# Softmax denominators of an attention unit: two accumulating transfers and five GpSimd additions into one key tile, with a new order of the unit's work

### What is the reference?

```python
h = layernorm(x, g1, be1) * (1.0 + scale_msa) + shift_msa      # x: (8, 1024, 512) float32
qkv = (h @ Wqkv + bqkv).reshape(B, L, 3, H, HD)                # H = 16 heads, HD = 32
attn = softmax(einsum('blhd,bmhd->bhlm', q, k) * HD ** -0.5)   # over 1024 keys
out = einsum('bhlm,bmhd->blhd', attn, v).reshape(B, L, D)
x = x + gate_msa * (out @ Wproj + bproj)
...                                                            # MLP with exact GELU, then RMS norm
```

### What was edited?

In each unit two accumulating transfers add key tile 0 into 1 and 2 into 3, and GpSimd adds tiles 1, 3, 5, 6 and 7 into tile 4: 5 and 6 in the unit itself, 1, 3 and 7 in the next one. One group of matmuls with ones then gives the denominators. Key tiles 0 to 3 have buffers of their own, 4 to 7 go round through four. `ORDER` is new, and `POOL_ORDER` sets GpSimd's steps: a digit is an addition, A and B are the transfers, l the remainder for the projection, and a minus in front means the unit before. In stage 1 the second chunk of x is loaded ahead of the second halves of the raw weights, the norm's vectors are made ahead of all the features, ScalarE takes the square root first, and the maxima of unit 0 are sent ahead of the last two value stores. In the tail GpSimd does the last unit's three late additions ahead of the next remainder.

```diff
-    ORDER = ("smsmsmgsmwVVsmmmasssmVsmsmsmsmsDssmsmsmsmsmVmsm"
-             "ssmmsmsVtDrpnVVV!mssjmjmjsmjmjssmsjmjsmsjmjjmjj")
+    ORDER = ("mgsamsmsmVVwmsmssmmsmVsmmmsssmVssmmsmssmsmsVss"
+             "mmssVtDsr!psmVVnmmsmssmjsmjjjmssmjmmjsjjmmjjjsj")
+    POOL_ORDER = "-1-3A-7Bl56"
-    SUMMED = KT - 2
-    ROUND_TILES = (0, 1, 4)
-    BEFORE = {0: 1, 1: 4, 4: 0}
+    ROTATING = 4
+    PAIRS = {"A": (0, 1), "B": (2, 3)}
...
         def probs(u, kt):
-            if kt in ROUND_TILES:
-                return probs_round[(u + ROUND_TILES.index(kt)) % 3]
-            return probs_own[kt]
+            if kt < KT - ROTATING:
+                return probs_own[kt]
+            return probs_round[(u + kt) % ROTATING]
+        POOL_STEPS = [(what, POOL_ORDER[i - 1:i] == "-") for i, what in enumerate(POOL_ORDER)
+                      if what != "-"]
+        SUMS = ([int(w) for w, before in POOL_STEPS if w.isdigit() and not before]
+                + [int(w) for w, before in POOL_STEPS if w.isdigit() and before])
         def sums_done(u, kt):
-            return (SUMMED - 1) * u + max(kt, 1)
+            return len(SUMS) * u + SUMS.index(kt) + 1
...
# sp_stage1
+            sp.dma_start(x_bufs[1][:, :, :], x_chunk(1)).then_inc(a_x[1], 16)
             for k in range(KD):
                 sp.wait_ge(act_wsplit, k + 1)
                 sp.wait_ge(pool_wsplit, k + 1)
                 sp.dma_start(wqkv_raw[k][:, :],
                              t["Wqkv"][k * P:(k + 1) * P, RAW:2 * RAW]).then_inc(a_wraw[k], 16)
-            sp.dma_start(x_bufs[1][:, :, :], x_chunk(1)).then_inc(a_x[1], 16)
...
                     sp.dma_start(v_dram[b, at:at + P, :],
                                  v_out[n % 3][:, :]).then_inc(a_v[n % 3], 16)
+                    if c == NC - 1 and i == 1:
+                        send_max(sp, 0)
...
# pe_stage1
-            for f in range(2):
-                pe_features(pe, 0, f)
             pe_norm_vectors(pe, 0)
-            for f in range(2, KD):
+            for f in range(KD):
                 pe_features(pe, 0, f)
...
# act_stage1
+            act_sqrt(act, 0)
             act_norm_rows(act, 0, 0)
-            act_sqrt(act, 0)
             act_norm_rows(act, 0, 1)
-            for k in range(KD - 1):
+            for k in range(KD):
                 act_split_wqkv(act, 0, k)
-            act_feature(act, 0, 0)
-            act_split_wqkv(act, 0, KD - 1)
-            for f in range(1, KD):
+            for f in range(KD):
                 act_feature(act, 0, f)
...
         def sp_attention(sp):
-            send_max(sp, 0)
             sp.wait_ge(pe_proj1, NC * 12)
...
-        def pe_denominators(pe, u, n):
-            if n == 0:
-                if u - PROJ_LAG >= 0:
-                    pe.wait_ge(dve_gated, u - PROJ_LAG + 1)
-                elif u:
-                    pe.wait_ge(dve_attn, u)
-                pe.wait_ge(pool_sum, sums_done(u, SUMMED - 1))
-                term = probs(u, 0)
-            else:
-                pe.wait_ge(a_merge[u % 2], 16 * (u // 2 + 1))
-                term = probs(u, LAST)
+        def pe_denominators(pe, u):
+            if u - PROJ_LAG >= 0:
+                pe.wait_ge(dve_gated, u - PROJ_LAG + 1)
+            elif u:
+                pe.wait_ge(dve_attn, u)
+            pe.wait_ge(pool_sum, len(SUMS) * (u + 1))
             for h in range(GH):
-                i = pe.matmul(psum[h * HD:(h + 1) * HD, DEN_BANK, :], ones[:, :], term[:, h, :],
-                              start=n == 0, stop=n == 1)
+                i = pe.matmul(psum[h * HD:(h + 1) * HD, DEN_BANK, :], ones[:, :],
+                              probs(u, KT - ROTATING)[:, h, :], start=True, stop=True)
             i.then_inc(pe_den, 1)
...
         def act_wait_for_buffer(act, u, kt):
+            if kt >= KT - ROTATING:
+                before = KT - ROTATING + (kt + 1) % ROTATING
+                act.wait_ge(pe_pv, KT * (u - 1) + before + 1)
+                if before == KT - ROTATING:
+                    act.wait_ge(pe_den, u)
+                else:
+                    act.wait_ge(pool_sum, sums_done(u - 1, before))
+            else:
+                act.wait_ge(pe_pv, KT * (u - 1) + kt + 1)
+                if kt % 2:
+                    act.wait_ge(pool_sum, sums_done(u - 1, kt))
+                else:
+                    act.wait_ge(a_pair["AB"[kt // 2]], 16 * u)
...
-        def pool_merge(pool, u):
-            pool.wait_ge(act_exp, KT * (u + 1) * GH)
-            pool.wait_ge(pe_pv, KT * (u + 1))
-            pool.dma_start(out=probs(u, LAST)[:, :, :], in_=probs(u, SUMMED)[:, :, :],
-                           accum_op=ALU.add).then_inc(a_merge[u % 2], 16)
+        def pool_pair(pool, u, which):
+            of, to = PAIRS[which]
+            pool.wait_ge(act_exp, (u * KT + to + 1) * GH)
+            pool.wait_ge(pe_pv, KT * u + to + 1)
+            pool.dma_start(out=probs(u, to)[:, :, :], in_=probs(u, of)[:, :, :],
+                           accum_op=ALU.add).then_inc(a_pair[which], 16)
+        def pool_add(pool, u, kt):
+            total = probs(u, KT - ROTATING)
+            first = kt == SUMS[0]
+            if first:
+                pool.wait_ge(act_exp, (u * KT + KT - ROTATING + 1) * GH)
+                pool.wait_ge(pe_pv, KT * u + KT - ROTATING + 1)
+            else:
+                pool.wait_ge(pool_sum, sums_done(u, kt) - 1)
+            if kt < KT - ROTATING:
+                pool.wait_ge(a_pair["AB"[kt // 2]], 16 * (u + 1))
+            else:
+                pool.wait_ge(act_exp, (u * KT + kt + 1) * GH)
+            pool.tensor_tensor(total[:, :, :], total[:, :, :], probs(u, kt)[:, :, :],
+                               ALU.add).then_inc(pool_sum, 1)
...
             for u in range(NU):
-                if u:
-                    pool_merge(pool, u - 1)
-                total = probs(u, 0)
-                for kt in range(1, SUMMED):
-                    ...
+                for what, before in POOL_STEPS:
+                    v = u - before
+                    if v < 0:
+                        continue
+                    if what in PAIRS:
+                        pool_pair(pool, v, what)
+                    elif what == "l":
+                        if u - PROJ_LAG >= 0:
+                            pool_project(pool, u - PROJ_LAG)
                     else:
+                        pool_add(pool, v, int(what))
...
# pe_tail
-            pe_denominators(pe, NU - 1, 0)
             pe_project(pe, at + 1, tail_bank(at + 1))
-            pe_denominators(pe, NU - 1, 1)
+            pe_denominators(pe, NU - 1)
...
         def pool_tail(pool):
             pool_project(pool, TAIL[0])
-            pool_merge(pool, NU - 1)
+            for what, before in POOL_STEPS:
+                if before:
+                    pool_add(pool, NU - 1, int(what))
             for n in (1, 2, 3, 4):
                 pool_project(pool, TAIL[n])
```

More of the change, by code:

```diff
@@ L168, in build_block @@
         negmax_lo = early("negmax_lo", [GH * TT, P], fp32r)
-        probs_round = [early("probs_round0", [P, GH, CH])]
+        probs_own = [early("probs0", [P, GH, CH])]
         wproj_hi = wproj_region("wproj_hi", [P, KD, D], fp32r)
@@ L175, in build_block @@
         project_region = Region(top=True)
-        probs_round += [s2(f"probs_round{i}", [P, GH, CH]) for i in (1, 2)]
-        probs_own = {kt: s2(f"probs{kt}", [P, GH, CH]) for kt in range(KT)
-                     if kt not in ROUND_TILES}
+        probs_own += [s2(f"probs{kt}", [P, GH, CH]) for kt in range(1, KT - ROTATING)]
+        probs_round = [s2(f"probs_round{i}", [P, GH, CH]) for i in range(ROTATING)]
         k_stack.append(s2("k_stack1", [ROWS, GH, L], fp32r))
@@ L268, in build_block @@
         a_gated, a_g = sems("a_gated", 2), sems("a_g", 2)
-        a_merge = sems("a_merge", 2)
+        a_pair = {"A": sem("a_pair01"), "B": sem("a_pair23")}
         a_wr, act_w12, pool_w12 = sems("a_wr", 3), sem("act_w12"), sem("pool_w12")
@@ L421, in sp_early_load @@
             elif j == 4:
-                sp.dma_start(probs_round[0][:, :, :],
+                sp.dma_start(probs_own[0][:, :, :],
                              t["Wproj"].rearrange("(k p) n -> p k n", p=P)).then_inc(a_wproj, 16)
@@ L698, in act_stage1 @@
                     act.wait_ge(side_free, 16)
-                    act.activation(wproj_hi[:, :, :], probs_round[0][:, :, :],
+                    act.activation(wproj_hi[:, :, :], probs_own[0][:, :, :],
                                    ACT.Copy).then_inc(act_wprojhi, 1)
@@ L975, in dve_stage1 @@
                     dve.wait_ge(act_wprojhi, 1)
-                    dve.tensor_tensor(wproj_lo[:, :, :], probs_round[0][:, :, :],
+                    dve.tensor_tensor(wproj_lo[:, :, :], probs_own[0][:, :, :],
                                       wproj_hi[:, :, :].bitcast(fp32),
@@ L1161, in pe_attention @@
             for u in range(NU):
-                scores, values, dens, products = 0, 0, 0, 0
```

(41 more changed lines are left out.)

### What did one profiled run look like?

How to read it: one execution, slowest core, us unless ns; L and a number is a source line. 1 busy time by engine, 2 the same in 40 slices (tenths; PEclk the granted TensorE clock), 3 DMA queues, 4 the chain that set the end, 5 groups by cost and what they waited for, 6 DMA issues and landing times.

```text
span 3925.6 us, 50959 instructions
## 1 busy us (share of the span) xinstructions
PE 3862.8 (98%) x19147; PEld 2664.8 (68%) x19147; DVE 2442.4 (62%) x4023; ACT 1788.0 (46%) x3228; POOL 1985.7 (51%) x628
## 2 busy tenths in 40 slices
PE   8999999999999999999999999999999999999998
PEld 6787875445555555555555554788888888888887
DVE  4566557888888888888888884434433334344443
ACT  2222224666666666566666665433333333333333
POOL 1000005888888888889898989522222222222221
PEclk9999999999999999999999999999999999999999
DMA  6544464454445545554544454311111111111110
GB/s 223 189 178 170 183 212 110 107 119 111 107 112 119 121 95 123 114 117 100 129 111 110 107 124 108 107 36 43 35 43 41 48 47 57 43 35 43 36 43 22
DMA packets 194737, 390.78 MB, mean 100 GB/s; under 512 B 15492, under 2 KB 54468, under 8 KB 186300
## 3 DMA queue, kind: packets, MB, share of 16 engines
q1 hardware_dynamic: 185276, 320.41, 28.3%
q0 software_dynamic: 9216, 67.11, 8.3%
HBM read 201.77 MB, written 117.54 MB: 81 GB/s over the span
## 4 chain that ended last, share of the span: by engine, by line
PE 90%; DMA 5%; DVE 3%; POOL 1%; issue 1%; ACT 0%; SPq 0%; POOLq 0%; DVEq 0%; ACTq 0%
PE psum L1104 11%; PE psum L1118 11%; PE psum L594 11%; PE psum L473 10%; PE psum L474 10%; PE psum L475 10%; PE psum L1660 6%; PE psum L1658 6%; PE psum L1656 6%; PE psum L1151 4%; DMA probs<-probs 4%; PE psum L1137 3%; DVE max_part L924 1%; POOL probs_round L1360 1%; PE psum L527 1%
## 5 line engine op out<-in xcount | busy, mean ns | idle before, releaser
L924 DVE TENSOR_REDUCE max_part<-psum 128x1 f32<-128x512 f32 x2048 | 1291.5, 683 | 203.2 <-PE psum L594 195.1
L1360 POOL TENSOR_TENSOR probs_round<-probs_round,probs 128x2048 f32<-128x2048 f32 x192 | 880.2, 4585 | 20.2 <-POOL probs_round L1360 0.4
L1246 ACT ACTIVATE probs<-psum 128x512 f32<-128x512 f32 x1280 | 672.5, 602 | 435.4 <-PE psum L1104 431.5
L594 PE MATMUL psum<-k_stack,q_stack 96*128 96x512 f32 x2048 | 801.9, 408 | 2.9 <-DVE max_part L924 1.0
L1104 PE MATMUL psum<-q_stack,k_stack 98*128 98x512 f32 x2048 | 774.3, 409 | 5.4 <-DMA q_stack<-negmax_lo 3.7
L1820 DVE TENSOR_TENSOR g_parts<-g_full,g_parts 128x512 fp32r<-128x512 f32 x256 | 265.3, 1036 | 816.3 <-ACT g_parts L1714 816.3
L1360 POOL TENSOR_TENSOR probs_round<-probs_round,probs_round 128x2048 f32<-128x2048 f32 x128 | 589.1, 4602 | 124.8 <-ACT probs_round L1246 96.5
L1104 PEld LDWEIGHTS psum<-q_stack,k_stack 98*128 98x128 f32 x2048 | 382.4, 189 | 268.2 <-ACT probs L1246 94.1
L1710 ACT ACTIVATE g_full<-psum,cols 128x512 f32<-128x512 f32 x256 | 176.5, 689 | 816.8 <-PE psum L475 816.4
L1915 POOL TENSOR_TENSOR y_out<-y_out,rows 128x512 f32<-128x512 f32 x60 | 77.5, 1292 | 876.9 <-DVE y_out L1855 876.9
L594 PEld LDWEIGHTS psum<-k_stack,q_stack 96*128 96x128 f32 x2048 | 388.1, 189 | 162.7 <-DVE max_part L924 94.6
(11 more groups left out here) (178 smaller groups left out, 5027.1 us busy)
## 6 DMA issues: line engine op xcount, KB each, us to landing
qk_parts<-qk_out SPq DMA_DIRECT2D x128, 512.0 KB, 2.8
probs<-probs POOLq DMA_DIRECT2D x64, 1024.0 KB, 7.5
k_stack<-qk_parts SPq DMA_DIRECT2D x96, 512.0 KB, 6.8
q_stack<-qk_parts SPq DMA_DIRECT2D x192, 256.0 KB, 9.4
x_in<-in_x SPq DMA_DIRECT2D x16, 1024.0 KB, 5.4
v_rows<-v_out SPq DMA_DIRECT2D x64, 256.0 KB, 2.0
v_group<-v_rows SPq DMA_DIRECT2D x32, 512.0 KB, 15.1
gated_attention<-gated SPq DMA_DIRECT2D x64, 256.0 KB, 2.1
```

The costliest lines, as they stand in the source:

```text
L594: pe.matmul(psum[:, SMAX[at.turn % 3], :], q_stack[u % 3][0:PARTS, h, i * P:(i + 1) * P], k_stack[G % 2][0:PARTS, h, kh * CH:(kh + 1) * CH ...
L924: dve.reduce_max(max_part[:, n:n + 1], psum[:, SMAX[at.turn % 3], :], AX.X).then_inc(dve_smax, 1)
L1246: act.activation(probs(u, kt)[:, h, :], psum[:, ST[n % 3], :], ACT.Exp, scale=SCALE).then_inc(act_exp, 1)
L1360: pool.tensor_tensor(total[:, :, :], total[:, :, :], probs(u, kt)[:, :, :], ALU.add).then_inc(pool_sum, 1)
```

### What were the times without the change?

| what | value |
|---|---|
| median time | 3926.02 us |
| profiled execution: its own time, its span | 3927.36 us, 3925.6 us |
| TensorE matmul, share of the span | 98% (3862.8 us) |
| GpSimd, VectorE, ScalarE busy, share of the span | 51%, 62%, 46% |
| stretch 1200 to 2000 us (attention): TensorE, GpSimd, VectorE, ScalarE busy | 794.8, 707.8, 673.3, 497.7 us of 800 |
| one unit, from its values of key tile 6 of the unit before (1499.50 us) to the next such (1527.60 us) | 28.10 us |
| TensorE idle before the first score, until the row of maxima has landed | 3.74 us |
| TensorE idle before L1137, until the accumulating transfer has landed, 700 to 2500 us | 11.9 us in 10 waits |
| TensorE idle before L1151, until GpSimd has made a remainder (L1330), 700 to 2500 us | 7.0 us in 3 waits, longest 6.0 |
| accumulating transfer (probs<-probs), 64 of 1024 KB, median from issue to landing | 7.5 us |
| GpSimd's remainder for the projection (L1330), one | 1.28 us |

### Faster or slower?

Run time stayed within half a per cent, down by 0.34%.

The kernel after takes 3912.62 us (median of seven runs, 3911.62 to 3913.89), against 3926.36 us before in the same runs: a ratio of 0.9966, with a 95% interval of 0.9956 to 0.9975. The profiled execution has a span of 3910.8 us, 14.8 us less than before.

What follows compares the result with a forecast made beforehand. The prediction took TensorE's instruction stream to bound the attention stage, GpSimd close behind: 3926 - 11 (later units) - 2 (first nine) - 3 (first score) - 2 (start) + 6 (tail) = 3914 us, range 3888 to 3934.

Steps and rivals of the forecast that it cites:

- The stream's pace: Attention stage: TensorE bounds a unit at 28.1 us; only its own instruction stream or a new wait can move the time.
- The size of a unit's gain: Attention units: 0.86 us saved, 0.33 given back, 0.25 for the lone transpose; TensorE's stream 0.28 us shorter, to 27.8 us.
- stalls through GpSimd's loop: Attention units: GpSimd's loop comes close to TensorE's 27.8 us, so with some stalls 0.2 us a unit is counted.
- The waits for the transfer: First nine attention units: TensorE's wait for the accumulating transfer goes, 2 us saved.
- the term for the later units: Attention stage: 0.2 us saved in each of 55 units, 11 us in all.
- The first units: First nine attention units: 2 us faster, as the wait for the transfer goes.
- GpSimd's loop of five additions and an issue: From one denominators group to the next: about 3.1 us waiting, five additions, one issue and gaps, about 27.6 us.
- Its way to a slower kernel: Attention units: GpSimd's loop runs past 28.1 us, 0.3 us a unit through later releases; 3940 us; slower has chance 0.20.
- Start and first score: Norm vectors ahead of features save 2 us at the start; earlier first maxima save 3 of 3.74 us idle before first score.
- The tail: End of attention: three additions, 14 us, ahead of the next projection's remainder, minus the work that covers it, cost 6 us.

### Why the total came out as forecast while its terms did not

The main cause of the measured gain is that each unit's second group of denominators is no longer there. TensorE's own instruction stream paces the later units (the 54 from the tenth on), and a group of eight small matmuls (for values or for denominators) costs that stream its full 0.86 us. Three measured kernels give the later unit's mean: 28.36 us before; 28.11 us in the kernel before with only the wait for the accumulating transfer taken away; 27.25 us with its second group of denominators left out too. The change arrives at 27.76 us. So 0.25 us a unit came from the waits, 0.86 us from the group, and the rest of the change, with its new order, gave back 0.51 us. Over 54 units that is 13.5 + 46.4 - 27.5 = 32.4 us (0.60 us a unit); the rest of the kernel took more than half of it back, and 14.8 us are left in the profiled spans.

- **The stream's pace (right).** The forecast said that TensorE's stream bounds a unit, and that held. With one of the five additions left out the later units stayed at 27.71 us, and with key tile 1's addition moved forward as well, which frees its buffer 4.6 us earlier, at 27.70 us: GpSimd paces the ordinary unit neither by its work nor by that release. The forecast's prices for a group (0.86 us) and for a cluster (0.33 us; a cluster is one or more groups with other matmuls on both sides), with the 0.235 us that both traces have from one other matmul to the next and 76 of these in a unit, make 28.1 us for ten groups in five clusters (28.13 measured) and 27.25 for nine in five (27.27). Nine in six clusters, with 0.12 us for the maxima's transpose, which now stands alone between two scores, make 27.70 (27.70). By this count 0.45 of the 0.51 us given back are the sixth cluster and the transpose, and the other 0.06 stalls in single units; that is worked out and not shown by a run of its own, as the order with one cluster fewer ran into waits for VectorE and took 29.08 us a unit. The Trainium skill's "TensorEngine Tiling (Array Packing)", section Key Properties, says that changing the tiling mode drains the engine. The trace agrees: its 0.33 us a cluster come where the 128*32 groups meet the 128-column matmuls ahead of them and behind; no run varied the mode alone.
- **The size of a unit's gain (wrong).** The forecast took 0.25 us for the lone transpose, where the trace after shows 0.12. So the stream gets 0.41 us shorter by the count and 0.44 measured (28.14 to 27.70), where 0.28 were forecast. It then kept 0.2 us, with 0.08 for stalls through GpSimd's loop. That part was near: the later units' mean lies 0.06 us above their ordinary unit (27.76 and 27.70), and with one addition left out and key tile 1 added earlier it does not (27.70 and 27.70).
- **The waits for the transfer (wrong place).** Before, TensorE waited 11.9 us in ten waits for the accumulating transfer; the forecast put their end into the first nine units, at 2 us. Nine of the ten stand in the later units, 1.0 to 1.4 us each; taking them away alone, with both groups kept, brought 12 us. With that, the term for the later units is 32 us (28.8 between the marks, where the last unit's new wait of 3.4 us for its maxima is taken off), where 11 were forecast.
- **The first units (wrong sign).** Forecast 2 us faster, measured 3.7 us slower (27.04 to 27.56 us a unit). A loop that the forecast did not draw paces them: three additions until key tile 1's buffer is free, ScalarE's exponentials of that tile, then TensorE's work up to the values of key tile 4. Leaving out an addition behind these three left the units at 27.58 us; adding key tile 1 second instead of third as well brought them to 26.94 us, where by the trace VectorE's maxima, 0.60 us each, slow TensorE. The forecast had put GpSimd's loop of five additions and an issue at about 27.6 us, above the 27.04 us that these units took before, so its own number spoke against a gain here. That it comes close to the 27.56 us measured is luck: with one of the five additions left out these units took 27.58 us. Its way to a slower kernel, a loop through later releases of buffers, came true here and not in the later units.
- **Start and first score (one right, one of the wrong sign).** Sending the first maxima earlier, for which 3 us were forecast, took the 3.74 us of waiting away. Putting the norm vectors ahead of the features was to save 2 us and cost 1.1: the second features start at 23.96 instead of 22.83 us, as VectorE's small steps ran against GpSimd (below). The first score came 2.0 us earlier, and then unit 0 waited 4.7 us for a later unit's queries, a wait that the forecast did not have. Before, these queries landed at 642.45 us and were first used at 649.03; after, the new order was ready for them at 642.6 and they landed at 647.25. Why they landed later is open. In sum 3.3 us were lost by the third unit where 5 us were to be won.
- **The tail (right).** Forecast +6, measured +7.0 us. Three additions ahead of the next remainder for the projection make TensorE wait 11.9 instead of 6.0 us; the kernel after with these additions left out was 10.8 us faster. Not in the forecast were a wait of 2.7 us for the remainder ahead of that one and, the other way, one lone group of denominators fewer, about 1.2 us by the prices above.

The total, 12 us less forecast and 13.7 measured in the medians, came out by luck: these errors nearly cancel. By the start of one and the same group of matmuls in both traces, the later units gained 17.8 us more than forecast (28.8 against 11), the first units, the start and the first score fell 14.0 us short (7.0 lost where 7 were to be won), and the tail cost 1.0 us more: 2.8 us in sum, from 12 to the 14.8 us between the spans.

### What carries over to other kernels?

Where one engine's stream fills the span, count the stream: instructions at their distance from start to start, plus a price for every change between kinds of matmul; with prices read from the traces, three orders of this unit came out within 0.03 us. A wait that stands in a profile belongs to the units where it stands: look for each one before placing its gain. An order that costs an extra cluster may be buying distance between another engine's steps; moving the cluster away here made a unit 1.4 us slower (29.08 instead of 27.70 us).

### What did the runs show of the hardware?

VectorE's small additions and products ran as if they waited for GpSimd, a whole instruction each time. VectorE at the start, after:

```profile
17.92 0.19 DVE L791 TENSOR_TENSOR ln_shift<-psum,cols 128x32 f32<-128x32 f32 x1 [4.18 <-PE psum L523]
18.02 0.18 DVE L792 SCALAR_TENSOR_TENSOR ln_scale<-psum,cols 128x32 f32<-128x32 f32 x1
18.24 1.23 DVE L795 TENSOR_TENSOR ln_tmp<-ln_scale,cols 128x32 f32<-128x32 f32 x1
19.51 1.72 DVE L798 TENSOR_TENSOR ln_shift<-ln_shift,ln_tmp 128x32 f32<-128x32 f32 x1
21.16 1.83 DVE L799 TENSOR_TENSOR ln_scale<-ln_scale,cols 128x32 f32<-128x32 f32 x1
```

and GpSimd in the same microseconds:

```profile
15.84 7.10 POOL L1029 TENSOR_TENSOR wqkv_lo<-wqkv_raw,wqkv_hi 128x768 fp32r<-128x768 f32 x4 [14.15 <-ACT wqkv_hi L743]
```

GpSimd's four subtractions of some 1.78 us each end near 17.6, 19.4, 21.2 and 22.9 us, and VectorE's three long instructions end at 19.47, 21.23 and 22.99 us. The two that read PSUM took 0.19 and 0.18 us beside GpSimd. Before, the three long ones ran between GpSimd's third subtraction, which ended at 21.07 us, and its fourth, which began at 24.25 us, and took 0.18 to 0.19 us each:

```profile
21.33 0.19 DVE L791 TENSOR_TENSOR ln_tmp<-ln_scale,cols 128x32 f32<-128x32 f32 x1
21.56 0.19 DVE L794 TENSOR_TENSOR ln_shift<-ln_shift,ln_tmp 128x32 f32<-128x32 f32 x1
21.67 0.18 DVE L795 TENSOR_TENSOR ln_scale<-ln_scale,cols 128x32 f32<-128x32 f32 x1
```

The Trainium skill's "SBUF — State Buffer", section Who interferes with whom, says that a VectorE instruction with two inputs in SBUF contends with a GpSimd instruction that reads SBUF, and that the ports they share are an exclusive lock. These rows agree. The three instructions took 4.8 us instead of 0.6, so the move of the norm vectors lost VectorE some 4 us there; no run moved the two engines' work apart.
